# One stream of head periods through a batched cross-attention, with the probabilities split and turned ahead of the second product

### Which function is being tuned?

```python
q = (layernorm(x) @ Wq).reshape(B, Sq, H, D)
k = (ctx @ Wk).reshape(B, Skv, H, D)
v = (ctx @ Wv).reshape(B, Skv, H, D)
q, k = rmsnorm(q, gq), rmsnorm(k, gk)
attn = softmax(einsum('bqhd,bkhd->bhqk', q, k) / sqrt(D), axis=-1)
out = einsum('bhqk,bkhd->bqhd', attn, v).reshape(B, Sq, H * D) @ Wo
x = x + tanh(g_xattn) * out
x = x + tanh(g_ffn) * ffn(layernorm(x))
```

### What was edited?

The key stage, the query stage and the heads become one stream of 128 head periods that crosses the borders of batches. In period h the scores of head h are made, the probabilities of head h-2 multiply the context, head h-3 is projected, the query of head h+3 is made, and one tile of the next batch's keys is formed and squared. The exponentials are multiplied by the reciprocal of their sum as they are split into float16 halves, before they are transposed: ScalarE makes both high halves, GpSimd the low half of query tile 0 (in two operations), VectorE that of tile 1. Four DMA transposes on the SyncE queue, each of 128 x 1664 float16, replace the 26 TensorE transposes of a head. The projections of a batch's 16 heads are accumulated in one PSUM bank and added to x once. The split of the expert weights on GpSimd, six chunks for each batch, is spread over the periods.

```diff
+    PE_STEPS = "S2 {0} S3 Q V D0 D1 S4 D2 D3 {1} D4 S5 D5 P D6 D7 S6 {2} D8 D9 S7 D10 U {3} D11 D12 N0 N1 {4}"
+    ACT_STEPS = "O A1 {0} H1 E {1} A0 F {2} H0 {3} {4}"
+    DVE_STEPS = "T0 O T1 T2 D1 {0} T3 M0 L E T4 T5 D0 {1} F T6 {2} T7 M1 {3} {4}"
...
+    RING = [["", "C0", "", "", ""]] + [["K0", "K1", "K2", "K3", ""] for _ in range(12)] + [[""] * 5 for _ in range(3)]
+    for c, h in ((1, 4), (2, 8), (3, 11)):
+        RING[h][1] += f" C{c}"
+    RING[12] = ["K0 K1", "K2 K3", "J0 J1", "J2 J3", "X0"]
+    RING[14] = ["", "R0 R1", "R2 R3", "", ""]
...
-        S_BANK, T_BANK, O_BANK, V_BANK = bank[0:3], bank[3:6], bank[6], bank[7]
+        S_BANK, K_BANK, Q_BANK, V_BANK = bank[0:3], bank[3:5], bank[5], bank[7]
+        O_PS, SUM_PS = bank[6][:, 0:SQ], Q_BANK[:, SQ:SQ + 2 * QT]
...
+        def periods(pairs, period):
+
+            for n in range(-3, 3):
+                period(n // H, n % H)
+            with pairs as j:
+                for n in range(3, 2 * H + 3):
+                    period(Batch(j, n // H), n % H)
+            for n in range(H * (B - 2) + 3, B * H + 3):
+                period(n // H, n % H)
...
+            def turn_hi(b, h, q):
+                n, u = b * H + h, h % 2
+                if q == 0:
+                    sp.wait_ge(s_pv, n + 1)
+                    sp.sem_inc(paced_sp, 1)
+                sp.wait_ge(s_hi, 2 * n + q + 1)
+                sp.sem_inc(paced_sp, 1)
+                sp.dma_start_transpose(pt_hi[:, u, q, :, :], pq_hi[q][:, :]).then_inc(pt_ld[u][q], 16)
+
+            def turn_lo(b, h, q):
+                n, u = b * H + h, h % 2
+                sp.wait_ge(s_lo1 if q else s_lo0, n + 3)
+                sp.sem_inc(paced_sp, 1)
+                sp.dma_start_transpose(pt_lo[:, u, q, :, :], pq_lo[q][:, :]).then_inc(pt_ld[u][q], 16)
...
+            def period(b, h):
+                if there(b, h, 1):
+                    load_rk(*at(b, h, 1))
+                for q, f in ((1, turn_hi), (1, turn_lo)):
+                    if there(b, h, -1):
...
+                for q, f in ((0, turn_hi), (0, turn_lo)):
+                    if there(b, h):
+                        f(b, h, q)
...
+            def low_half(b, h):
+                n, u = b * H + h, h % 2
+                pool.wait_ge(s_hi, 2 * n + 1)
+                pool.sem_inc(paced_pool, 1)
+                pool.tensor_tensor(SP[u][0][:, :], SP[u][0][:, :], rden[:, u, 0:1].broadcast_to([P, KV]), ALU.mult
+                                   ).then_inc(pn_chain, 1)
+                pool.wait_ge(pn_chain, n + 1)
+                pool.sem_inc(paced_pool, 1)
+                pool.tensor_tensor(pq_lo[0][:, 0:KV], SP[u][0][:, :], pq_hi[0][:, 0:KV], ALU.subtract).then_inc(s_lo0, 1)
...
-                def tr(h, u, g):
-                    n = b * H + h
-                    if g == 0:
-                        pe.wait_ge(s_exp, n * 2 + 4)
-                    last = {0: -1, 1: -3, 2: -2}.get(g, g - 3)
-                    pe.wait_ge(s_lo, n * 7 + last + 8)
-                    for s in range(2):
-                        t = 2 * g + s
-                        if t < NKT:
-                            r = KROWS[t]
-                            for q in range(QT):
-                                m = pe.transpose(T_BANK[g % 3][0:r, s * SQ + q * P:s * SQ + (q + 1) * P],
-                                                 SP[u][q][:, t * P:t * P + r], ident[:, :])
-                    m.then_inc(s_tr, 1)
...
+            def pv(b, h, t):
+                n, u = b * H + h, h % 2
+                if t == 0:
+                    pe.wait_ge(s_ol, n + 2)
+                    for q in range(QT):
+                        pe.wait_ge(pt_ld[u][q], 16 * (n - u) + 64)
+                    pe.wait_ge(ctx_lo_s, 3 * b + 3)
...
+                r, par = KROWS[t], parity(b)
+                m = splits3(pe, O_PS.rearrange("p (q c) -> p q c", q=QT), (ctx_hi[0:r, par, t, :], ctx_lo[0:r, par, t, :]),
+                            (pt_hi[0:r, u, :, t, :], pt_lo[0:r, u, :, t, :]), start=(t == 0), stop=(t == NKT - 1))
...
+            def project(b, h):
+                pe.wait_ge(s_ol, b * H + h + 3)
+                if h == 0:
+                    pe.wait_ge(s_acc, b * 1 + 1)
+                for q in range(QT):
+                    m = splits3(pe, V_BANK[:, q * DM:(q + 1) * DM],
+                                (ot_hi[:, q * P:(q + 1) * P], ot_lo[:, q * P:(q + 1) * P]), (vo_hi[:, h, :], vo_lo[:, h, :]),
+                                start=(h == 0 and q == 0), stop=(h == H - 1 and q == QT - 1))
+                m.then_inc(s_vo, 1)
...
-                def p_hi(h, g):
-                    n = b * H + h
-                    act.wait_ge(s_pv, n * NG + g + 1)
-                    act.wait_ge(s_tr, n * NG + g + 1)
-                    for r, w in group_parts(g):
-                        m = act.activation(pt_hi[0:r, g, w, :], T_BANK[g % 3][0:r, :].rearrange(
-                            "p (s q) -> p s q", s=2)[:, w, :], ACT.Copy)
-                    m.then_inc(s_hi, 1)
...
+            def high_half(b, h, q):
+                n, u = b * H + h, h % 2
+                act.wait_ge(pt_ld[1 - u][q], 16 * (n + u) + 32)
+                act.wait_ge(s_rd, 2 * n + q + 1)
+                act.activation(pq_hi[q][:, 0:KV], SP[u][q][:, :], ACT.Copy, scale=rden[:, u, q:q + 1]).then_inc(s_hi, 1)
...
-                def p_rest(h, g):
-                    n = b * H + h
-                    dve.wait_ge(s_hi, n * NG + g + 1)
-                    for r, w in group_parts(g):
-                        m = dve.tensor_tensor(pt_lo[0:r, g, w, :], T_BANK[g % 3][0:r, :].rearrange(
-                            "p (s q) -> p s q", s=2)[:, w, :], pt_hi[0:r, g, w, :], ALU.subtract)
-                    m.then_inc(s_lo, 1)
...
+            def reciprocal(b, h, q):
+                n, u = b * H + h, h % 2
+                dve.wait_ge(s_exp, 2 * n + q + 3)
+                dve.reciprocal(rden[:, u, q:q + 1], psum_p[:, u, q:q + 1]).then_inc(den_chain, 1)
+                dve.wait_ge(den_chain, 2 * n + q + 1)
+                dve.tensor_scalar(rden[:, u, q:q + 1], rden[:, u, q:q + 1], P_SCALE, None, ALU.mult).then_inc(s_rd, 1)
...
+            def low_half(b, h):
+                n, u = b * H + h, h % 2
+                dve.wait_ge(s_hi, 2 * n + 2)
+                dve.scalar_tensor_tensor(out=pq_lo[1][:, 0:KV], in0=SP[u][1][:, :], scalar=rden[:, u, 1:2],
+                                         in1=pq_hi[1][:, 0:KV], op0=ALU.mult, op1=ALU.subtract).then_inc(s_lo1, 1)
...
+            def add_batch(b):
+                dve.wait_ge(s_vo, b * H + H + 1)
+                for q in range(QT):
+                    xt = x_all[:, ds(b * QT + q, 1), :]
+                    m = dve.scalar_tensor_tensor(out=xt, in0=V_BANK[:, q * DM:(q + 1) * DM], scalar=gates[:, 2:3], in1=xt,
+                                                 op0=ALU.mult, op1=ALU.add)
+                m.then_inc(s_acc, 1)
...
-                def add_head(h):
-                    n = b * H + h
-                    dve.wait_ge(den_chain, 2 * n + 2)
-                    dve.wait_ge(s_vo, n + 2)
-                    for q in range(QT):
-                        xt = x_all[:, ds(b * QT + q, 1), :]
-                        m = dve.scalar_tensor_tensor(out=xt, in0=V_BANK[:, q * DM:(q + 1) * DM],
-                                                     scalar=rden[:, q:q + 1], in1=xt, op0=ALU.mult, op1=ALU.add)
-                    m.then_inc(s_acc, 1)
```

More of the change, by code:

```diff
@@ L52, in __call__, with __init__, __add__, __sub__ @@
             self.eng.sem_inc(self.carrier, 1)
+class Batch:
+    def __init__(self, pair, one):
+        self.pair, self.one = pair, one
+    def __add__(self, d):
+        return Batch(self.pair, self.one + d)
+    def __sub__(self, d):
+        return Batch(self.pair, self.one - d)
+    def __mul__(self, k):
+        return self.pair * (2 * k) + self.one * k
+    def __rmul__(self, k):
+        return self * k
 def among_first(t, n):
@@ L157, in flamingo_layer @@
[L157 to L167, removed]
@@ new lines, in period @@
+            def period(b, h):
+                chunk = chunk_of(b, h) if there(b, h) else None
+                if chunk:
+                    load_weights(*chunk[1], *chunk[0][1:])
+                if h == GUESS_AT and prepares(b + 1):
+                    key_norms(b + 1)
+                if h % 2 == 1 and there(b, h, 1):
+                    query_norms(*at(b, h, 1))
+                if h in SPLIT_AT and prepares(b + 1):
+                    ctx_low(b + 1, list(SPLIT_AT).index(h), h)
+                if there(b, h):
+                    low_half(b, h)
+                if chunk:
+                    split_weights(*chunk[0])
@@ L493, in _ @@
+            for i, h in enumerate(SPLIT_AT):
+                ctx_low(0, i, h)
+            periods(pool.Fori(0, B // 2 - 1), period)
             pool.wait_ge(f_zero, 16 * NS)
@@ L580, in _ @@
-            for c in range(4):
-                ctx_t(0, c)
-            keys(0)
```

(124 more changed lines are left out.)

891 lines of the change are left out of this document (366 added, 525 removed).

### What does the profiler show before the change?

How to read it: one execution, slowest core, us unless ns; L and a number is a source line. 1 busy time by engine, 2 the same in 40 slices (tenths; PEclk the granted TensorE clock), 3 DMA queues, 4 the chain that set the end, 5 groups by cost and what they waited for, 6 DMA issues and landing times.

```text
span 2492.2 us, 59203 instructions
## 1 busy us (share of the span) xinstructions
PE 2328.5 (93%) x16437; PEld 1592.9 (64%) x16437; DVE 1912.6 (77%) x5246; ACT 1475.9 (59%) x2608; POOL 324.0 (13%) x590
## 2 busy tenths in 40 slices
PE   4999999999999999999999999999999998999897
PEld 3467755776477756776477756776577756776564
DVE  6778886888788887888788877888688788886433
ACT  3755575556655575556655675557655674555332
POOL 2130003100230013100220013000220012300202
PEclk6999999999999999999999999999999999999998
DMA  5041103210131103210131104210221002324212
GB/s 197 24 132 70 53 1 102 89 61 27 43 117 66 53 1 111 87 66 14 60 113 66 40 1 133 79 65 1 82 104 57 36 24 99 126 90 170 101 56 79
DMA packets 61463, 180.29 MB, mean 72 GB/s; under 512 B 6912, under 2 KB 34704, under 8 KB 60176
## 3 DMA queue, kind: packets, MB, share of 16 engines
q1 hardware_dynamic: 51152, 146.01, 16.6%
q0 software_dynamic: 10176, 32.51, 4.0%
HBM read 153.30 MB, written 25.20 MB: 72 GB/s over the span
## 4 chain that ended last, share of the span: by engine, by line
PE 78%; ACT 8%; issue 7%; DVE 5%; ACTq 1%; DMA 1%; SPq 0%; DVEq 0%
PE bank L281 21%; PE bank L282 19%; PE bank L283 19%; PE bank L692 15%; ACT sp L974 5%; PE bank L620 2%; DVE pt_lo L1283 1%; ACT pt_hi L982 1%; PE bank L646 1%; DVE sp L1258 1%; DMA qp_lo<-in_L_xattn_Wo_dram 1%; DVE ht_lo L1451 1%; PE bank L813 0%; DVE xn L1128 0%; PE bank L557 0%
## 5 line engine op out<-in xcount | busy, mean ns | idle before, releaser
L982 ACT ACTIVATE pt_hi<-bank 128x512 f16<-128x512 f32 (+1 forms) x896 | 505.6, 564 | 633.4 <-PE bank L692 633.0
L1283 DVE TENSOR_TENSOR pt_lo<-bank,pt_hi 128x512 f16<-128x512 f32 (+1 forms) x896 | 580.3, 648 | 171.8 <-ACT pt_hi L982 171.1
L1258 DVE CUSTOM_DVE_ANT_0 sp<-bank,rk_bcast 128x400 f32<-128x400 f32 (+1 forms) x1024 | 563.2, 569 | 37.1 <-PE bank L283 34.8
L692 PE MATMUL bank<-ident,sp 128*128 128x128 f32 (+1 forms) x3328 | 516.4, 275 | 42.2 <-ACT sp L974 42.2
L281 PE MATMUL bank<-pt_hi,ctx_hi 128*128 128x256 f16 (+1 forms) x1664 | 455.5, 274 | 29.2 <-DVE pt_lo L1283 21.9
L974 ACT ACTIVATE sp<-sp,nbias,rq 128x1601 f32<-128x1601 f32 x256 | 438.7, 1714 | 51.6 <-DVE nbias L1276 51.6
L692 PEld LDWEIGHTS bank<-ident,sp 128*128 128x128 f32 (+1 forms) x3328 | 388.2, 141 | 111.7 <-issue 89.1
L283 PE MATMUL bank<-pt_hi,ctx_lo 128*128 128x256 f16 (+1 forms) x1664 | 453.3, 272 | 0.0
L282 PE MATMUL bank<-pt_lo,ctx_hi 128*128 128x256 f16 (+1 forms) x1664 | 453.1, 272 | 0.0
L281 PE MATMUL bank<-ctxt_hi,qp_hi 128*128 128x400 f16 (+1 forms) x1024 | 343.6, 336 | 12.0 <-DVE mx L1258 6.1
L283 PE MATMUL bank<-ctxt_hi,qp_lo 128*128 128x400 f16 (+1 forms) x1024 | 341.7, 334 | 0.0
(11 more groups left out here) (223 smaller groups left out, 3138.1 us busy)
## 6 DMA issues: line engine op xcount, KB each, us to landing
rk_bcast<-keys_inverse_norms SPq DMA_DIRECT2D x128, 800.5 KB, 4.2
split_weights<-xn POOLq DMA_DIRECT2D x54, 256.0 KB, 2.5
w<-split_weights SPq DMA_DIRECT2D x8, 1536.0 KB, 16.1
xn<-_L_ffn_gate_up_proj_dram POOLq DMA_DIRECT2D x32, 256.0 KB, 2.9
ctx_f<-in_ctx_dram SPq DMA_DIRECT2D x8, 768.0 KB
xn<-in_L_ffn_down_proj_dram POOLq DMA_DIRECT2D x16, 256.0 KB, 3.2
sorted_tokens<-zeros SPq DMA_DIRECT2D x23, 128.0 KB, 2.1
xs_in<-sorted_tokens SPq DMA_DIRECT2D x23, 128.0 KB, 2.0
```

Of the source, the lines that this page charges most:

```text
L692: m = pe.transpose(T_BANK[g % 3][0:r, s * SQ + q * P:s * SQ + (q + 1) * P], SP[u][q][:, t * P:t * P + r], ident[:, :])
L982: m = act.activation(pt_hi[0:r, g, w, :], T_BANK[g % 3][0:r, :].rearrange("p (s q) -> p s q", s=2)[:, w, :], ACT.Copy)
L1258: dve.tensor_tensor_reduce(SP[u][q][:, c0:c0 + cn], S_BANK[SCORE_BANK[k]][:, 0:cn], RK[u][:, c0:c0 + cn], 1.0, NEG, ALU.mult, ALU.max, mx4 ...
L1283: m = dve.tensor_tensor(pt_lo[0:r, g, w, :], T_BANK[g % 3][0:r, :].rearrange("p (s q) -> p s q", s=2)[:, w, :], pt_hi[0:r, g, w, :], ALU.s ...
```

### What were the times without the change?

| | before |
|---|---|
| device time, median of 3 | 2494.12 us (2493.74 to 2494.62) |
| profiled execution, time / span | 2493.76 us / 2492.2 us |
| TensorE (PE) busy | 2328.5 us, 93% |
| VectorE (DVE) busy | 1912.6 us, 77% |
| ScalarE (ACT) busy | 1475.9 us, 59% |
| GpSimd (POOL) busy | 324.0 us, 13% |
| mean granted TensorE clock | 0.984 |
| moved by DMA | 180.29 MB, mean 72 GB/s |

### Did it help?

Run time went up by 3.6%.

The changed kernel takes 2584.16 us (2577.85 to 2588.36, 4 runs) beside 2494.37 us for the kernel before, measured with it: 1.036 times as long, 95% interval 1.033 to 1.039. The profiled execution has a span of 2586.8 us.

The account below looks back on a forecast made before the run. TensorE was taken to bound the attention before; after, three nearly equal loops: about 110 us before the first heads, 128 periods of 13.6 (1741), 25 to fill and drain, about 205 at the end: 2080 us, between 1950 and 2260.

Parts of the forecast that it names:

- 128 periods of 13.6 us: The stream of head periods: three loops of nearly equal length seldom mesh, so 13.6 us each, 1741 us in all.
- 340 us around them: Time outside the periods: about 110 us before the first batch's heads, 25 to fill and drain, about 205 after the last head.
- TensorE's part: TensorE per head period: 26 transposes, 2.9 us, go; 12.9 us stay in a period with keys, 10.3 without.
- VectorE's work per head: VectorE loses low halves of transposes and most adds, gains half a split: from 14.0 us a head to 11.
- GpSimd's loop: GpSimd in each head period becomes heavy: two passes over 1601 columns 7.2 us, with norms and weights some 11 us.
- the ring of high half, two passes and landing: Wait of the next high half for high half, low half and transpose landing: 1.7 + 7.2 + about 4, near 13 us.
- GpSimd's whole work: GpSimd's work in a head period, the two passes with norms and weights: some 11 us.
- of nearly equal length: The three loops in a head period are nearly equal and seldom mesh, so a period was taken as 13.6 us.
- The passes: GpSimd's two operations over 1601 columns for a low half, at 1155 ns for 512 columns: 7.2 us.
- The rival that was named: DMA transposes each holding their queue 4.2 us: period 21 us, kernel about 3000 us; slower by over 0.2% had chance 0.13.

### Why was the prediction wrong?

The forecast was 2080 us, between 1950 and 2260, from 128 periods of 13.6 us and 340 us around them; the chance given to slower was 0.13. Measured were 2584 us: periods of 17.4 us on average and about 363 us around them. So the period explains 480 of the 504 us.

**TensorE's part was right, but for one period in a batch.** The forecast took 26 transposes, 2.9 us a head, off TensorE and left 12.9 us in a period with keys. In a kernel with the same matrix products but another order on the engines, undisturbed key periods take 12.9 to 13.2 us with TensorE never idle. The forecast did not price the period in which a batch's last two key tiles fall together: TensorE fills 16.5 us there. VectorE's work per head fell from 14.0 us to 13.0 over the same 280 us (207.75 us there, in 16 of the longer periods), a smaller fall than to the 11 us forecast.

**The step that failed is GpSimd's loop.** The forecast priced the ring of high half, two passes and landing at 13 us, and GpSimd's whole work at 11 us, and let these run side by side as loops "of nearly equal length". But the passes, the weight chunks and the norms share one in-order queue, and the chunks come in six periods of sixteen. A period without a chunk took 13.1 us with the norms of two heads and 13.2 us without them: these norms alone fit beside the rest. A chunk does not: with it, its store and the wait for that store to land (5.5 us) a period took 17.3 us, and with the norms as well 24.0 us. In the first seven batches the six periods with a chunk took 19.6 us each, 36 us a batch more than forecast, of 59 us in all.

Another 22 us a batch lie in three periods without a chunk, at the end of a batch's key work (20.6, 19.1 and 22.8 us against 13.6). There it is not GpSimd's queue alone: in the first, three operations of VectorE took 5.3 us beside GpSimd's passes, in the second, TensorE was busy for 18.22 of 19.10 us with two key tiles, and in the third, the key norms held GpSimd for 9.8 us. That the periods without a chunk came near the forecast 13 us does not show the ring right either: from 1213 to 1240 us the chain that ended last ran through TensorE for 81% of the time, with the granted clock at 0.74 in the first of the two periods.

The main cause of the slowdown is the low half of tile 0 on GpSimd: with this one step moved to VectorE, and nothing else changed, the kernel took 2269.14 us instead of 2584, faster than the kernel before by 9%. With one of the two passes left out it took 2321.15 us; with only most of the wait for the store removed, by chunks in every second period, 2466.75 us; and with the low half moved, the chunks apart gave nothing more (2279.31 us). Moving the low half takes away both its place in GpSimd's queue and its overlap with VectorE; how the 315 us divide between the two no run shows.

**The wait for the store was not seen.** The forecast's 11 us for GpSimd held only busy time. The load of a chunk waits for the store of the chunk before, which with chunks in consecutive periods was issued only 6 us earlier: 46 waits, 267.6 us in all.

**The passes were sized well, their neighbours not.** The two passes took 2.94 and 3.52 us, together 6.5 us where 7.2 were forecast. But VectorE's pass over the other tile took 2.84 us beside them, and 1.91 us with GpSimd's passes gone. The forecast had no term for that; its rows showed no such overlap, with GpSimd busy for 13% of the span.

**The rival that was named was the wrong one, but not without ground.** It said that slow turns of 4.2 us each, one after the other and behind the broadcast load, would make a period of 21 us. The turns land after 4.9 us, but one is issued before the other has landed, and with 7 of 13 blocks of each left out the changed kernel gained 40 us of 2584. The forecast gave no term to the DMA engines' time. An estimate for it: SyncE's queue's share of the sixteen engines' time, in a kernel of 2202 us with GpSimd out of the ring and the steps reordered, beyond its share in the kernel before, (0.785 x 2200 - 0.166 x 2492) / 512, is 2.6 us of all sixteen for one turn, 10.3 us for a head. In that kernel (2202 us in one run, 2242 in another), the same cut of the turning gave 2129.7 us, while 1.8 us of VectorE's work less in each key period gave nothing (2226.23 us). So turning is the next bound: the DMA engines are busy for 13.5 us in a period of that kernel, a little over TensorE's 12.7.

**What the parts of the change gave.** With the low half on VectorE the change as a whole is worth 9%, and 12% with the steps reordered and the broadcast load on another queue. The adding up of projections in PSUM is hardly part of that: undone in a kernel of 2228 us (the low half on VectorE, behind the next period's reciprocal), it gave 2233 us. With half the turning the kernel is still 50 us above the forecast, but little of that is the period: in its profiled run (2122.86 us) the exponentials of one head follow those of the next after 13.7 us, and about 368 us lie around the 128 periods where 340 were forecast. What stays open is how much of the turns' lateness better spacing could hide; putting the broadcast load on another queue did not (2204 us, 2193 to 2232).

### What carries over to other kernels?

Before work goes to an engine with a low busy share, list everything in that engine's queue in order, period by period, with the landings it waits for, and set it against the ring that the new work joins: what does not fit into the ring's own waits makes the period longer. Here the norms alone fitted, a chunk with the landing of its store did not; a busy share says nothing of that. When a removal gives nothing, keep it and try it again after the next bound has moved: half the turning was worth 8 us in one order of the steps and 72 or more in a better one. A DMA transpose takes TensorE's work away but has a price in DMA engine time that belongs in the sum as a loop of its own.

### What did the runs show of the hardware?

VectorE and GpSimd hold each other up. The timeline of VectorE and then of GpSimd in the changed kernel (start, duration, operation):

```profile
1177.47 2.80 DVE L318 TENSOR_SCALAR rs<-rs 128x4 int32<-128x4 int32 x1
1180.31 0.17 DVE L319 TENSOR_SCALAR rs<-rs 128x4 int32<-128x4 int32 x1
1180.44 3.32 DVE L1209 TENSOR_SCALAR ssc<-ssc 128x208 f32<-128x208 f32 x1
```

```profile
1177.40 2.85 POOL L580 TENSOR_TENSOR sp<-sp,rden 128x1601 f32<-128x1601 f32 x1
...
1180.43 3.22 POOL L584 TENSOR_TENSOR pq_lo<-sp,pq_hi 128x1601 f16<-128x1601 f32 x1 [0.18 <-POOL sp L580]
```

An operation over four columns takes 2.80 us and ends where GpSimd's pass ends; its median is 0.17 us. The third line, over 208 columns, takes 3.32 us beside the second pass, and 0.27 us in the kernel without GpSimd's passes. GpSimd's first pass is stretched in turn, from 2.85 up to 4.44 us; the one at 1047.59 us took 4.43 us with VectorE's pass over the other tile running from 1046.07 to 1049.31. The Trainium skill, GPSIMD Engine Reference, section Specifications, says that the two engines share their interfaces to SBUF, with contention for VectorE instructions in a 2-port mode or with two SBUF inputs. The trace agrees for the pass with two SBUF inputs (2.84 against 1.91 us); which mode the short operations ran in, no run here shows.

A turn of 128 x 1664 float16 moves its 0.43 MB in packets of 256 bytes (875,264 of 929,955 packets are under 512 bytes, 6,912 before) and takes the sixteen engines 2.6 us by the sum above, some 166 GB/s. That sum charges the turns with the slowing of other transfers beside them; the 256-byte packets alone, added up in the trace of the 2202 us run, took 1242 us of all sixteen engines, 2.4 us a turn or 176 GB/s. The queue's plain transfers in the kernel before moved 146.01 MB in 16.6% of 2492 us, some 353 GB/s. The Trainium skill, Advanced Engine Details and Errata, section X-Bar Transpose (TRN2), has transposes as fast as regular DMAs, at 350 to 400 GB/s. The measurement here is about half of that, and decides.
